# Graph attention on 16 maps a core: first map's x on two queues, later loads held, small vector work and one product pair moved

## The edit

The second half of map 0's x is issued by ScalarE as its first instruction and not by SyncE as its third. SyncE still waits for map 0, then loads map 1, and now waits for map 1 to land before it issues the loads of maps 2 to 4. On VectorE, the 128x1 vector `bn_diff` goes from slot 1 to slot 6 and `bn_part` from slot 2 to slot 7. The first score block of map 0 is issued in two halves, the first half ahead of two products of constants, as soon as the first half of the queries is split. In iteration s=1 of the main loop the first wide pair of map 4 goes from behind `attend(1, 5)` to ahead of `attend(1, 6)`, so that one score block stands before it.

```diff
@@ -299,11 +299,12 @@
 
             sp.dma_start(x_sb[:, 0, HALVES[0]], x[0][:, HALVES[0]]).then_inc(first_half_loaded, 16)
             sp.dma_start(weights_sb[:, :], weights).then_inc(weights_loaded, 16)
-            sp.dma_start(x_sb[:, 0, HALVES[1]], x[0][:, HALVES[1]]).then_inc(x_loaded[0], 16)
             sp.dma_start(adj_sb[:, :], adj).then_inc(adj_loaded, 16)
             sp.wait_ge(x_loaded[0], 16)
             for b in range(1, XSLOTS):
                 sp.dma_start(x_sb[:, b, :], x[b]).then_inc(x_loaded[b], 16)
+                if b == 1:
+                    sp.wait_ge(x_loaded[1], 16)
             for b in range(LAST):
                 if b >= 1 and b - 1 + XSLOTS < B:
                     load_next(b - 1)
@@ -513,6 +514,7 @@
                                bias=bn_shift[:, 0:1]).then_inc(last_relu, 1)
 
 
+            act.dma_start(x_sb[:, 0, HALVES[1]], x[0][:, HALVES[1]]).then_inc(x_loaded[0], 16)
             act.wait_ge(made_const, 2)
             act.activation(first_exp[:, :], minus_half[:, :], ACT.Exp)
 
@@ -743,12 +745,6 @@
                     split_q(0, 0, 1)
                 if t in (1, 2):
                     first_recip(t - 1)
-                if t == 1:
-                    dve.tensor_tensor(bn_diff[:, :], vec[:, BT:BT + 1], vec[:, MEAN:MEAN + 1],
-                                      ALU.subtract).then_inc(bn_chain, 1)
-                if t == 2:
-                    dve.wait_ge(bn_chain, 3)
-                    dve.tensor_tensor(bn_part[:, :], bn_diff[:, :], bn_scale[:, :], ALU.mult).then_inc(bn_chain, 1)
                 if t == 4:
                     first_recip(2)
                     first_recip(3)
@@ -757,7 +753,12 @@
                 if t == 6:
                     split_q(1, 0)
                     split_q(1, 1)
+                if t == 6:
+                    dve.tensor_tensor(bn_diff[:, :], vec[:, BT:BT + 1], vec[:, MEAN:MEAN + 1],
+                                      ALU.subtract).then_inc(bn_chain, 1)
                 if t == 7:
+                    dve.wait_ge(bn_chain, 3)
+                    dve.tensor_tensor(bn_part[:, :], bn_diff[:, :], bn_scale[:, :], ALU.mult).then_inc(bn_chain, 1)
                     first_recip(5)
                 if t == 8:
                     norm_shift()
@@ -856,9 +857,9 @@
                 for _ in range(products):
                     pe.matmul(score_ps[:, 1, 0:P], zeros[:, :], zeros[:, :], start=True, stop=True)
 
-            def scores(b, k):
-                if k == 0 and b < PROJECTED:
-                    pe.wait_ge(q_split, 4 * b + (3 if b == 0 else 4))
+            def scores(b, k, halves=(0, 1)):
+                if k == 0 and 1 <= b < PROJECTED:
+                    pe.wait_ge(q_split, 4 * b + 4)
                 if k == 0 and b >= PROJECTED:
                     pe.wait_ge(q_arranged, b - PROJECTED + 1)
                     pe.wait_ge(queries_loaded[b % 2], 16 * QUERY_READS * ((b - PROJECTED) // 2 + 1))
@@ -868,10 +869,13 @@
 
                     pe.wait_ge(exp_done, NB * b + k - 1)
                 rows = q_side(b, 0)[:, k * P:(k + 1) * P]
-                for cols in HALVES:
-                    done = pe.matmul(score_ps[:, k % 2, cols], rows, q_side(b, 1)[:, cols],
+                for h in halves:
+                    if (b, k) == (0, 0):
+                        pe.wait_ge(q_split, h + 2)
+                    done = pe.matmul(score_ps[:, k % 2, HALVES[h]], rows, q_side(b, 1)[:, HALVES[h]],
                                      start=True, stop=True)
-                done.then_inc(scores_done, 1)
+                if halves[-1] == 1:
+                    done.then_inc(scores_done, 1)
 
             def values_and_adj(b, half):
 
@@ -981,6 +985,7 @@
             pe.wait_ge(adj_scaled_done, 1)
             pe.transpose(att_ps[:, 0, 0:C], adj_scaled[:, :], ident[:, :]).then_inc(const_mm, 1)
             keep_warm(WARM[1])
+            scores(0, 0, (0,))
 
             pe.wait_ge(neg_copied, 1)
             pe.wait_ge(bv_spread, 1)
@@ -988,7 +993,7 @@
             pe.matmul(att_ps[:, 1, C:2 * C], bv_cols[:, :], adj_sT_neg[:, :], start=True,
                       stop=True).then_inc(const_mm, 1)
             for t in range(START_SLOTS):
-                scores(t // NB, t % NB)
+                scores(t // NB, t % NB, (1,) if t == 0 else (0, 1))
                 if t == 1:
                     values_and_adj(0, 0)
                 if t == 2:
@@ -1046,7 +1051,11 @@
                         attend(s, 3)
                         values_and_adj(2, 1)
                         continue
+                    if s == 1 and k == 6:
+                        values_adj_queries(s + 3, 0)
                     attend(s, k)
+                    if s == 1 and k == 5:
+                        continue
                     if s >= 2 and k == 0 and s + 2 < B:
                         values_adj_queries(s + 2, 3)
                     if k >= 5 and s + 3 < B:
```

## What the kernel has to compute

```python
# per map x[b]: C=128 channels, N=1024 points; wq: 32x128, adj: 128x128 (used as wv and as wt)
x_q = einsum('dc,bcn->bnd', wq, x);  x_k = einsum('dc,bcn->bdn', wq, x)
attn = softmax(x_q @ x_k, axis=-1)
attn = attn / (EPS + attn.sum(axis=1, keepdims=True))
x_v = einsum('dc,bcn->bdn', adj, x) + bv[None, :, None]
x_r = einsum('bdn,bnm->bdm', x_v, attn)
t = einsum('dc,bcn->bdn', adj, x - x_r) + bt[None, :, None]
t = (t - bn_mean[None, :, None]) * rsqrt(bn_var + BN_EPS)[None, :, None]
t = t * gamma[None, :, None] + beta[None, :, None]
out = layernorm(x + (x + relu(t)), axis=-1)
```

## The kernel as it stood

| What | Value |
|---|---|
| device time, median of 3 (lowest, highest) | 368.15 us (367.85, 421.88) |
| the profiled execution: time; span of its slowest core | 368.31 us; 366.8 us |
| TensorE busy | 353.7 us, 96% of the span |
| VectorE, ScalarE, GpSimd busy | 77%, 65%, 44% |
| TensorE busy from 12 to 18 us | 4.40 of 6.00 us |
| TensorE busy from 18 to 24, 24 to 30, 30 to 45, 45 to 66 us | 6.00, 5.88, 14.95, 20.53 us |
| TensorE busy from 66 to 340 us | 273.93 of 274.00 us |
| granted TensorE clock up to 340 us | 1.00 |
| ScalarE's wait before its copies of the second half of map 0's queries | 0.18 us, at 8.45 us |
| loads of maps 1 to 4, issued from 6.35 us; GpSimd's first work on map 1 | starts at 12.34 us |

### Its profile

One profiled execution on the slowest core, in us unless ns is written; L12 is line 12 of the kernel. 1 busy time (PEld: TensorE's weight loads), 2 busy tenths in 40 slices (PEclk: granted clock), 3 DMA queues, 4 the chain that ended last, 5 costly groups with the idle time before them and its releaser, 6 DMA issues.

```text
span 366.8 us, 8389 instructions; the slowest of 8 cores (365.4 to 366.8 us)
## 1 busy us (share of the span) xinstructions
PE 353.7 (96%) x2759; PEld 337.9 (92%) x2759; DVE 284.1 (77%) x565; ACT 239.1 (65%) x378; POOL 160.0 (44%) x143
## 2 busy tenths in 40 slices
PE   7899999999999999999999999999999999999990
PEld 6699999999999999999999999999999999999990
DVE  2977976678878887787878888787888878898664
ACT  5687677766667586766758586676858666575410
POOL 1525515643555534355553434555443445331541
PEclk9999999999999999999999999999999999999996
DMA  3600014064463726546461555547264553622112
GB/s 83 218 4 2 1 56 145 31 193 122 176 145 144 167 94 189 152 151 144 171 172 68 183 158 170 119 168 177 80 191 134 181 108 127 162 117 58 60 59 115
DMA packets 28412, 45.78 MB, mean 125 GB/s; under 512 B 3152, under 2 KB 20560, under 8 KB 28368
## 3 DMA queue, kind: packets, MB, share of 16 engines
q1 hardware_dynamic: 28224, 44.97, 40.9%
q10 hardware_dynamic: 144, 0.26, 0.2%
HBM read 26.08 MB, written 19.14 MB: 123 GB/s over the span
## 4 chain that ended last, share of the span: by engine, by line
PE 87%; DMA 3%; DVE 2%; issue 2%; POOL 2%; ACT 1%; DVEq 0%; POOLq 0%; SPq 0%; ACTq 0%
PE att_ps L917 58%; PE score_ps L872 15%; PE turn_ps L906 4%; PE turn_ps L908 4%; PE turn_ps L907 4%; DMA x_sb<-x 3%; POOL x_lo L352 1%; DVE neg_max L622 1%; POOL vt L359 1%; DVE queries L601 0%; DVE last_stats L721 0%; ACT probs L491 0%; PE turn_ps L891 0%; PE turn_ps L892 0%; PE turn_ps L890 0%
## 5 line engine op out<-in xcount | busy, mean ns | idle before, releaser
L917 PEld LDWEIGHTS att_ps<-values,probs 128*128 128x128 f32 x2048 | 247.7, 191 | 12.2 <-issue 1.9
L917 PE MATMUL att_ps<-values,probs 128*128 128x129 f32 x2048 | 249.4, 274 | 1.1 <-POOL values L366 0.8
L491 ACT ACTIVATE probs<-score_ps,neg_max 128x1024 f32<-128x1024 f32 x128 | 142.6, 1114 | 97.9 <-DVE neg_max L622 97.6
L622 DVE TENSOR_REDUCE neg_max<-score_ps 128x1 f32<-128x1024 f32 x128 | 155.8, 1218 | 29.3 <-PE score_ps L872 27.8
L872 PE MATMUL score_ps<-queries 96*128 96x512 f32 x256 | 86.1, 419 | 0.9 <-ACT probs L491 0.9
L382 POOL TENSOR_TENSOR y_sb<-y_sb,x_sb 128x1024 f32<-128x1024 f32 x15 | 35.6, 2375 | 83.5 <-ACT y_sb L501 82.9
L352 POOL TENSOR_TENSOR x_lo<-x_sb,x_hi 128x1024 fp32r<-128x1024 f32 x15 | 35.4, 2363 | 64.8 <-ACT x_hi L450 64.6
L359 POOL TENSOR_TENSOR vt<-vt,value_bias 128x512 f32<-128x512 f32 x32 | 40.8, 1275 | 11.4 <-ACT vt L461 11.4
L674 DVE SCALAR_TENSOR_TENSOR pre<-att_ps,col_inv,vt 128x128 f32<-128x128 f32 x128 | 37.6, 345 | 6.1 <-DVE col_inv L665 2.6
L872 PEld LDWEIGHTS score_ps<-queries 96*128 96x128 f32 x256 | 40.0, 190 | 1.8 <-issue 1.3
L375 POOL TENSOR_TENSOR values<-vt,values 128x256 f32<-128x256 f32 (+1 forms) x45 | 33.6, 760 | 6.2 <-DVE values L655 6.2
(11 more groups left out here) (89 smaller groups left out, 208.4 us busy)
## 6 DMA issues: line engine op xcount, KB each, us to landing
x_sb<-x SPq DMA_DIRECT2D x15, 512.0 KB, 4.0
out<-y_sb SPq DMA_DIRECT2D x15, 512.0 KB, 2.7
shuffle<-squares SPq DMA_DIRECT2D x14, 512.0 KB, 4.4
shuffled<-shuffle SPq DMA_DIRECT2D x56, 128.0 KB, 3.1
q_stage<-q_shuffle SPq DMA_DIRECT2D x39, 128.0 KB, 4.2
queries<-q_shuffle SPq DMA_DIRECT2D x39, 128.0 KB, 4.0
q_shuffle<-q_parts SPq DMA_DIRECT2D x13, 256.0 KB, 2.1
x_sb<-x SPq DMA_DIRECT2D x2, 256.0 KB, 3.8
```

The costliest lines, as they stand in the source:

```text
L491: act.activation(to, score, ACT.Exp, bias=neg_max[:, p, k:k + 1], accum_out=row_sum[:, p, k:k + 1]).then_inc(exp_done, 1)
L622: dve.tensor_reduce(neg_max[:, b % 2, k:k + 1], score_ps[:, k % 2, :], AX.X, ALU.max, negate=True).then_inc(max_done, 1)
L917: done = pe.matmul(att_ps[:, (b * NO + g) % 2, at:at + VW], probs[:, b % 2, i, j * P:(j + 1) * P], values[:, b % 2, i, :], start=(i == 0 a ...
```

## Measured

Change in run time: +0.44%.

| | before | changed |
|---|---|---|
| device time, median | 368.0 us | 369.69 us (369.19 to 370.02, 4 runs) |
| ratio of changed to before | | 1.0044, 95% interval 1.0031 to 1.0058 |
| profiled execution | 368.31 us | 369.46 us |
| span, median of the eight cores (lowest, highest) | 365.7 us (365.4, 366.8) | 367.2 us (366.6, 367.9) |
| TensorE busy 24 to 30, 30 to 36 us, core 4 | 5.83, 6.00 us | 5.64, 5.57 us |

The changed kernel is slower by 1.7 us: the interval of the ratio lies wholly above 1. The rows of the changed kernel's slowest core, core 2, that answer to the earlier trace rows come first, out of the timeline from the start to 34 us (start, duration, instruction, [idle before <- what ended it]).

The account below looks back on a forecast made before the run. TensorE, busy from 66 to 340 us, was taken as the bound, so only idle stretches at the start could pay. -1.0 - 0.45 + 0.8 = -0.65 us, with some weight on bn_part not held, gave 367.3 us, range 366.3 to 368.2.

Parts of the forecast that it names:

- That x_lo would hold bn_part: VectorE behind slot 7's row maximum: next row maximum at about 30.1 us, third score block of map 1 waits, 0.7 us lost.
- bn_part's 0.13 us in its old place: Slot 2 on VectorE before the change: bn_part, same size as bn_diff, took 0.13 us with GpSimd idle.
- A gain of 1.0 us at the first attend: First slots: without bn_diff in slot 1 and with map 1 earlier, first attend goes from 17.82 to about 16.8 us.
- The loads of map 0: Start: map 0's second half arriving earlier, together with the split score block, gives at most ScalarE's 0.18 us.
- the case that it thought strongest for the other side: Slower: bn_part's hold costs its whole 1.4 us, map 0's loads delay the weights by 0.5 us; about 368.6 us.
- The split score block: First score block of map 0: with the earlier second half, at most ScalarE's 0.18 us gained.
- The moved product pair: Wide pair, which waited 0.47 us for x_lo: a score block put before it covers nearly all, 0.45 us gained.
- The premise that everything before 66 us is carried on one for one: TensorE is busy 273.93 of the 274 us from 66 to 340 us, so changes at the start carry to the end.

## Review

### Why the prediction was wrong

The forecast was 367.3 us, 0.7 us faster; measured were 369.69 us, 1.7 us slower than the 368.0 us of before. Where a start is named below without its core, it is the median of the eight cores of one traced execution. Slot 0 is the first score block, slot 24 the first of map 3, at about 70 us.

**The main cause.** bn_part, a 128x1 product, was put on VectorE behind the row maximum of slot 7, where GpSimd's 2.39 us subtraction for x_lo is under way. It took 1.26 us instead of 0.16, and the next row maximum followed its predecessor by 2.40 us instead of 1.34. With both small vectors moved to slot 3, where GpSimd is idle, the changed kernel took 368.44 us instead of 369.69; with bn_part left where it is but written with one tensor input instead of two, it took 0.20 us and the kernel 368.4 us. So 1.0 us (slot 0 to slot 24 in the traces, 60.27 to 59.26 us) to 1.3 us (the times) hang on this one instruction.

**That x_lo would hold bn_part was foreseen, but sized too small.** The forecast had the mechanism and the place right and priced it at 0.8 us: 0.7 us for a delayed score block, 0.1 for the other vector, bn_diff. From slot 0 to slot 24 it was 1.19 us: 1.0 us for bn_part and 0.19 us for bn_diff. The step that failed here was to count the delay at one score block alone. That block, the third of map 1, came 0.58 us later, near the forecast's 0.7. But the late exponential also delayed ScalarE's copy of vt by 1.06 us, and the products that wait for this copy carried 0.92 us on to the next score block, which was 1.00 us late. The forecast also read bn_part's 0.13 us in its old place as taken with GpSimd idle; by the trace GpSimd was in the last 0.1 us of an addition (15.86 to 17.14 us, bn_part from 17.04). The run with the vectors in slot 3 shows it with GpSimd idle: 0.16 us.

**A gain of 1.0 us at the first attend was forecast; there was a loss of 0.9 us.** This is the step that failed worst, and it turned the sign: without the gain the forecast's own terms add up to 0.35 us slower. It was read from the page's core: there the first attend waited 0.82 us for map 1's x_lo and started at 17.82 us. The other seven cores of the same kernel started it at 16.42 to 16.88 us, and the median went from 16.65 to 17.58 us with the change. The page shows the slowest core, and what was special to it was taken for the kernel. Map 1's x_lo did come 3 us earlier with the change, as forecast; it freed an engine that on most cores nobody waited for. Even on the page's core, the 0.98 us of bn_diff in slot 1 cost nothing at slot 3: its row maximum started 0.62 us after the median of the cores, exactly as far behind as it had been at slot 0. What that core lost further, 0.55 us, it lost at the attend, by the wait for GpSimd.

**The loads of map 0 were forecast to help by up to 0.18 us; they cost 0.67 us in the traces.** With the second half in flight beside the first, the first half's rounding starts at 4.81 us instead of 4.12 and the weights' at 5.62 instead of 4.74. The second half itself lands about 0.65 us sooner: the load that SyncE issues when it is in goes out at 4.98 us instead of 5.63. But ScalarE rounds it behind the late weights, at 5.80 us instead of 5.63. The first projection needs the first half and the weights. The kernel before with this edit alone had its first row maximum at 11.68 us instead of 11.01. Over many executions it weighs less on most cores and more on the slowest: the changed kernel without this edit took 368.91 us, 0.8 us less, while the span of its median core was in mean 0.2 us shorter and that of its slowest 0.7 us; the kernel before with the edit alone was in mean 0.1 to 0.2 us longer on cores 0 to 3, which is within their scatter. The forecast had looked at the load that it moved and not at what its bytes would take from their neighbours; it kept that only as a risk of 0.5 us, in the case that it thought strongest for the other side, and the 368.6 us of that case lay outside its own range of 366.3 to 368.2. The Trainium skill, page "DMA: Bandwidth & Descriptors", section "Queues, rings and completion order", states that the queues of SyncE and ScalarE own rings on the same DMA engines, which serve them in turn. By that rule a second queue divides the engines and adds none, and the trace agrees: first half 0.69 us later, weights 0.88 us later, second half 0.65 us sooner.

**The split score block was folded into those 0.18 us; it cost 0.35 us.** It stands ahead of two products of constants in TensorE's order and waits for the queries' split, so the products start 0.96 us after the negated adjacency instead of 0.56, and VectorE needs their result before the first row maximum. That row maximum comes 2.43 us after the negated adjacency in the kernels with the split block and 2.08 or 2.09 us in those without. With the block whole and the rest as changed, the span of the median core was in mean 0.36 us shorter.

**The moved product pair was right.** It had waited 0.47 us for x_lo, and a score block was put ahead of it. Forecast was a gain of 0.45 us, measured 0.48 us with only the pair and the hold of the later loads left of the change: slot 24 at 70.15 us instead of 70.63, and cores 0 to 3 were 0.48 us shorter in mean over eleven executions.

**The sum.** In the traces it is 0.67 + 0.35 (1.03 measured up to slot 0) + 1.19 - 0.48 = 1.7 us, against 1.68 us of lag at slot 24. The premise that everything before 66 us is carried on one for one held up to the last score block, where the lag is 1.69 us (339.74 to 341.43 us); at the end of the traced span it is 1.5 us. The spans of all executions give a check that doesn't rest on single traces:

| kernel | executions | span of the median core, mean | of the slowest core, mean |
|---|---|---|---|
| before | 25 | 365.82 us | 366.50 us |
| changed | 4 | 367.10 us | 368.10 us |
| both vectors in slot 3 | 11 | 365.90 us | 366.85 us |
| bn_part with one input | 11 | 366.13 us | 366.87 us |
| second half back on SyncE's queue | 7 | 366.92 us | 367.39 us |
| score block whole | 5 | 366.74 us | 367.62 us |

For the median core the parts are 1.20 (vectors) + 0.36 (block) + 0.18 (queue) - 0.48 (pair) = 1.26 us, and the change measured 1.28. So the vectors are by far the largest part, and the second queue is the one whose size depends on how it is measured.

What stays open: why the second queue costs some cores about 1.2 us and others 0.1, and whether the slowest core of an execution, which sets the time, ever gains from the earlier map 1 as the page's core promised. The trace of before has a wait of 0.5 us or more for it on two of eight cores, in one execution, and no run tried the hold of the loads alone.

### What to carry to other kernels

Before a wait on the page goes into a sum, look for it on the other cores: the page shows the slowest one, and its largest wait may be its own. A tiny VectorE operation with two tensor inputs in SBUF can cost the whole rest of what GpSimd is doing at that moment (here 1.26 us instead of 0.16). Give it one tensor input, or a slot in which GpSimd is idle, and check for slack in all that waits behind it and not in the next product alone. Issuing a load earlier on another queue delayed the loads beside it here, so it pays only if those are not needed first. And a time set by the slowest core can move by 0.7 us where the median core moves by 0.2, so look at both.

### What the runs showed of the hardware

The hold works in the other direction too. In the changed kernel, core 0, GpSimd's 128x1 bn_inv took 1.03 us where VectorE's two-input subtraction had begun 0.07 us ahead of it, and 0.55 us in the kernel before, where that subtraction began 0.28 us after it:

```profile
6.70 0.69 DVE L593 TENSOR_TENSOR x_lo<-x_sb,x_hi 128x512 fp32r<-128x512 f32 x1
6.77 1.03 POOL L341 TENSOR_TENSOR bn_inv<-bn_veps,minus_half 128x1 f32<-128x1 f32 x1 [4.97 <-DVE bn_veps L728]
```

```profile
5.92 0.55 POOL L340 TENSOR_TENSOR bn_inv<-bn_veps,minus_half 128x1 f32<-128x1 f32 x1 [4.11 <-DMA adj_sb<-adj]
...
6.20 0.69 DVE L591 TENSOR_TENSOR x_lo<-x_sb,x_hi 128x512 fp32r<-128x512 f32 x1 [0.27 <-ACT x_hi L450]
```

Over the eight cores of all eight traced kernels, bn_inv took 1.02 to 1.04 us in the 43 cases in which the subtraction was under way when it began, and ended 0.41 us after it. In the other 21 it took 0.55 us, but for two of 0.61 and 0.67.

The moment at which TensorE's products become fast is not the same on every core. The 128-column products that it makes from 1.4 us on took 421 ns each at first and 275 ns from some moment on; in the kernel before that moment lay anywhere from 4.1 us (core 5) to past 5.6 us (core 2). In the run with the second half back on SyncE's queue all cores but one were still slow at 5.6 us, and their first 128x512 products took up to 774 ns instead of some 440. The granted clock reads 1.00, the 2.4 GHz level, from 3 to 7.5 us on core 0 of both, so this figure does not show the difference, and its cause stays open. In that run the negated adjacency, which comes behind these products, started at 9.29 us where the kernel before had 8.93, with the loads of map 0 issued alike.
